# Low rank product in two pairs of PSUM banks, tile 1's rows copied first, attention norms in two parts, the last rows split over two engines

### What does this kernel compute?

```python
def bitlinear(x, w_latent):
    scale = clip(mean(abs(w_latent), axis=1), 1e-05, None)
    tern = clip(round(w_latent / scale), -1.0, 1.0)
    return x @ (tern * scale).T

def ffn(x):                       # w_fc 4096x1024, u 4096x16, v 16x1024
    h = bitlinear(x, w_fc) + gate * (x @ v.T @ fast_b.T @ u.T)
    r = maximum(h, 0.0)
    return bitlinear(r * r, w_proj)   # w_proj 1024x4096

x = x + layernorm(attention(layernorm(x)))   # mask leaves 516 rows of a batch with any key
x = x + layernorm(ffn(layernorm(x)))
```

### Which lines change?

The low rank products of odd units go into the two banks `pjp`, those of even units stay in `xp`, and TensorE waits for the cut two units back instead of one. The turned rows of tile 1 are copied by ScalarE at the start of step 33 instead of the end of step 34. The staging ring has 9 slots up to unit 48, 8 up to 56 and 7 behind that (before: 9 up to 57, then 6), and tile 1's column groups start at step 37 instead of 36, 16 of them by step 47 instead of 12 by step 46. The norms of attention (`ln`, `residual`) are cut in two: VectorE takes the statistics, then the next square, then applies the norm. The last 128 rows are scaled half on VectorE and half on ScalarE and stored by halves.

```diff
-NRING9 = 58
-SLOT = [n % NSLOT if n < NRING9 else (6, 7, 8, 0, 1, 2)[n - NRING9]
-        for n in range(NUNIT)]
+SLOT = [n % NSLOT for n in range(49)] + [5, 6, 7, 8, 0, 1, 2, 3,
+                                         6, 7, 8, 0, 1, 2, 3]
...
 SUMS = [[u for u in range(8, NUNIT)
-         if u - (8 if u < NRING9 else 6) == n] for n in range(NUNIT)]
+         if u - (8 if u < 49 else 7 if u < 57 else 6) == n] for n in range(NUNIT)]
...
-    CHUNKS[36 + 11 * c // 12 if c < 12 else 35 + c if c < 20 else 36 + c
+    CHUNKS[37 + 11 * c // 16 if c < 16 else 17 + 2 * c if c < 20 else 36 + c
            ].append(c)
...
-PLACE = {12: 49, 16: 50, 20: 58, 24: 63}
+PLACE = {12: 40, 16: 49, 20: 57, 24: 63}
...
@@ sync @@
-            after_norm2(NI - 1)
+            for half in range(2):
+                cols = slice(512 * half, 512 * half + 512)
+                sync.wait_ge(v_out, NI + half)
+                sync.dma_start(t_out[TOK - 128:TOK, cols], yy[1][:, cols]
+                               ).then_inc(d_out[1], 16)
...
@@ tensor @@
-                if i == NSUB + 3:
+                if i == NSUB:
                     te.wait_ge(v_lr, NFU)
...
+                if n > 1:
+                    te.wait_ge(v_lr, n - 1)
                 for half in range(2):
-                    if n > 0:
-                        te.wait_ge(v_lr, n)
-                    te.matmul(xh[half], uTs[0:16, c:c + 128],
+                    te.matmul((xh, pjb)[n % 2][half], uTs[0:16, c:c + 128],
...
             low_rank(0)
             turn(2)
+            low_rank(1)
             turn(3)
-            low_rank(1)
...
@@ scalar @@
+            rstd1(3)
             turned(2)
-            rstd1(3)
...
             for n in range(NUNIT):
+                if n == HCN + 1:
+                    for i in range(NSUB, 2 * NSUB):
+                        turned(i)
                 for hc in CHUNKS[n - 1] if n > 0 else ():
                     second(hc)
...
-                if n == HCN + 2:
-                    for i in range(NSUB, 2 * NSUB):
-                        turned(i)
...
             rstd2(NI - 1)
+            sc.wait_ge(a_y2, NI)
+            sc.wait_ge(v_nm, 1)
+            settled(sc.activation(nmean[:, 1:2], nmean[:, 0:1], AF.Copy,
+                                  scale=rs2[:, NI - 1:NI]))
+            sc.activation(yy[1][:, 512:1024], yy[1][:, 512:1024], AF.Identity,
+                          scale=rs2[:, NI - 1:NI],
+                          bias=nmean[:, 1:2]).then_inc(a_half, 1)
...
@@ vector @@
+            def last_rows(i):
+
+                ve.wait_ge(v_y2, i + 1)
+                ve.tensor_scalar(nmean[:, 0:1], mv2[:, 2 * i:2 * i + 1], -1.0,
+                                 None, ALU.mult).then_inc(v_nm, 1)
+                ve.wait_ge(d_xr[1], 16 * (i // 2 + 1))
+                ve.wait_ge(a_y2, i + 1)
+                settled(ve.tensor_scalar(yy[1][:, 0:512], yy[1][:, 0:512],
+                                         mv2[:, 2 * i:2 * i + 1],
+                                         rs2[:, i:i + 1],
+                                         ALU.subtract, ALU.mult))
+                for half in range(2):
+                    cols = slice(512 * half, 512 * half + 512)
+                    if half == 1:
+                        ve.wait_ge(a_half, 1)
+                    ve.tensor_tensor(yy[1][:, cols], yy[1][:, cols],
+                                     xr[1][:, cols], ALU.add
+                                     ).then_inc(v_out, 1)
...
                     ve.scalar_tensor_tensor(
                         below[n % 2][:], stg[SLOT[n]][:], nthr[:, c:c + 1],
-                        xp[:], ALU.is_lt, ALU.subtract).then_inc(v_lr, 1)
+                        (xp, pjp)[n % 2][:], ALU.is_lt,
+                        ALU.subtract).then_inc(v_lr, 1)
...
                 ve.bn_aggr(amv[0:n, 2 * g:2 * g + 2],
                            ast6[0:n, :]).then_inc(v_lst, 1)
-                ve.wait_ge(a_lrs, g + 1)
...
                 stats(g, lrow[0:n, :])
+
+            def ln_end(g):
+                n = GROWS[g]
+                ve.wait_ge(a_lrs, g + 1)
                 if g > 0:
                     ve.wait_ge(p_lt, g)
                 ve.tensor_scalar(lnb[0:n, :], lrow[0:n, :],
...
                 stats(g, y)
+
+            def residual_end(k, y, x):
+                n = y.shape[0]
+                g = NG + k
+                ve.wait_ge(a_lrs, g + 1)
                 settled(ve.tensor_scalar(y, y, amv[0:n, 2 * g:2 * g + 1],
...
             def attend_end(t):
                 q, s = divmod(t - T_QUAD, QSTEPS)
-                if 0 <= q < 4 and s in STEP_S:
+                if 0 <= t < NG:
+                    ln_end(t)
+                elif 0 <= q < 4 and s in STEP_S:
                     weights_of(4 * q + STEP_S[s])
+                elif t == T_NORM:
+                    residual_end(0, yA, xA)
+                elif t == T_NORM + 1:
+                    residual_end(1, yB[:], xB)
...
-            norm1(3)
+            stats1(3)
             cut(0)
+            apply1(3)
             cut(1)
...
-            norm2(NI - 1)
-            plus_x(NI - 1)
+            last_rows(NI - 1)
```

More of the change, by code:

```diff
@@ L135, in build_nc @@
         rs2 = sbuf("rs2", [128, NI], F32)
+        nmean = sbuf("nmean", [128, 2], F32)
         wsum = sbuf("wsum", [128, NUNIT], F32)
@@ L330, in build_nc @@
         v_out = sem("v_out")
+        v_nm = sem("v_nm")
+        a_half = sem("a_half")
         v_own = sem("v_own")
@@ L470, in _ @@
                         after_norm2(i + s)
-            after_norm2(NI - 1)
+            for half in range(2):
[3 more added lines that the diff above has]
+                               ).then_inc(d_out[1], 16)
             sync.wait_ge(d_out[0], 16 * (NI // 2))
-            sync.wait_ge(d_out[1], 16 * (NI // 2))
+            sync.wait_ge(d_out[1], 16 * (NI // 2) + 16)
         @block.gpsimd
@@ L1465, in row_scores, with residual @@
                                  ALU.mult).then_inc(v_pn, 1)
-            def residual(k, y, x):
+            def residual(k, y):
                 n = y.shape[0]
@@ L1494, in attend @@
                 elif t == T_NORM:
-                    residual(0, yA, xA)
+                    residual(0, yA)
                 elif t == T_NORM + 1:
-                    residual(1, yB[:], xB)
+                    residual(1, yB[:])
             stats1(0)
```

### Where does the old version spend its time?

How to read it: one execution, slowest core, us unless ns; L and a number is a source line. 1 busy time by engine, 2 the same in 40 slices (tenths; PEclk the granted TensorE clock), 3 DMA queues, 4 the chain that set the end, 5 groups by cost and what they waited for, 6 DMA issues and landing times.

```text
span 1085.6 us, 15004 instructions; the slowest of 8 cores (1078.3 to 1085.6 us)
## 1 busy us (share of the span) xinstructions
PE 1007.6 (93%) x4933; PEld 457.8 (42%) x4933; DVE 564.8 (52%) x817; ACT 362.4 (33%) x697; POOL 40.3 (4%) x97
## 2 busy tenths in 40 slices
PE   2789767999999899999999999999999989999997
PEld 1233233444444344544544444445444444444443
DVE  3877968744654553553445344633445354544333
ACT  4688787531002431134211341123310232014200
POOL 0101112000000000000000000000000000000000
PEclk9998889999999999999999999999999999999999
DMA  8799779841453314620445134522144301311021
GB/s 267 178 259 265 201 200 217 188 105 59 142 158 93 99 48 107 162 51 7 74 111 125 46 45 79 154 59 65 46 110 136 78 21 30 114 51 40 1 72 45
DMA packets 106223, 116.93 MB, mean 108 GB/s; under 512 B 82317, under 2 KB 82573, under 8 KB 106148
## 3 DMA queue, kind: packets, MB, share of 16 engines
q1 hardware_dynamic: 102180, 103.64, 36.9%
q0 software_dynamic: 3728, 12.25, 5.9%
q10 hardware_dynamic: 240, 0.07, 0.0%
HBM read 87.79 MB, written 17.31 MB: 97 GB/s over the span
## 4 chain that ended last, share of the span: by engine, by line
PE 81%; DVE 5%; DMA 5%; issue 4%; ACT 3%; SPq 1%; POOL 0%; ACTq 0%; DVEq 0%; POOLq 0%
PE pjp L635 37%; PE fcb L618 30%; PE pjp L618 3%; DVE below L1393 1%; PE xp L781 1%; PE xp L635 1%; PE xp L744 1%; PE pt L618 1%; PE fcb L635 1%; ACT rpp L1012 1%; PE xp L681 1%; DMA lrow<-ctx 1%; ACT absd L1052 1%; DMA stg<-wfc 1%; DMA r<-v 1%
## 5 line engine op out<-in xcount | busy, mean ns | idle before, releaser
L618 PE MATMUL fcb<-xnT,Sfc 128*128 128x512 bf16 x1792 | 408.0, 385 | 9.9 <-DVE r L1369 9.4
L635 PE MATMUL pjp<-Spj,r 128*128 128x512 fp8e4 x1664 | 366.8, 380 | 1.7 <-DVE r2b L1369 1.7
L618 PEld LDWEIGHTS fcb<-xnT,Sfc 128*128 128x128 bf16 x1792 | 172.2, 99 | 226.0 <-issue 34.4
L1369 DVE TENSOR_TENSOR r<-fcb,rpp 128x512 bf16<-128x512 f32 x192 | 131.3, 690 | 217.9 <-ACT rpp L1012 217.7
L635 PEld LDWEIGHTS pjp<-Spj,r 128*128 128x128 bf16 x1664 | 160.8, 98 | 195.9 <-issue 7.3
L1012 ACT ACTIVATE rpp<-fcb,hsc 128x512 f32<-128x512 f32 x192 | 130.4, 686 | 210.1 <-PE fcb L618 201.1
L975 ACT ACTIVATE lv<-mv,cvecs 128x1 f32<-128x1 f32 x64 | 18.8, 293 | 286.2 <-DVE mv L1342 206.5
L1332 DVE TENSOR_TENSOR xy<-pjp,oscb 128x512 f32<-128x512 f32 x60 | 41.3, 689 | 132.4 <-PE pjp L635 132.4
L635 PE MATMUL pjp<-Spj,r2b 128*128 128x512 fp8e4 x256 | 55.4, 379 | 0.0
L1337 DVE BATCH_NORM_STATS2 s<-xy 128x6 f32<-128x512 f32 x64 | 44.4, 694 | 9.4 <-DVE xy L1332 6.1
L618 PE MATMUL pjp<-xnT,Sfc 128*128 128x512 bf16 x176 | 41.9, 388 | 7.0 <-ACT xnT L992 3.7
(11 more groups left out here) (166 smaller groups left out, 681.5 us busy)
## 6 DMA issues: line engine op xcount, KB each, us to landing
out<-xy SPq DMA_DIRECT2D x32, 512.0 KB, 2.9
xy<-x SPq DMA_DIRECT2D x31, 512.0 KB, 4.5
xs<-x SPq DMA_DIRECT2D x25, 512.0 KB, 4.6
xy<-wfc SPq DMA_DIRECT2D x16, 512.0 KB, 5.8
xy<-wpj SPq DMA_DIRECT2D x15, 512.0 KB, 5.3
stg<-wfc SPq DMA_DIRECT2D x10, 512.0 KB, 6.4
stg<-wpj SPq DMA_DIRECT2D x9, 512.0 KB, 5.4
xs<-wpj SPq DMA_DIRECT2D x8, 512.0 KB, 5.0
```

Of the source, the lines that this page charges most:

```text
L618: mm = te.matmul(bank, s_fc[:, dci * HF + hc * 128:dci * HF + hc * 128 + 128], xnT[:, dci * TT:(dci + 1) * TT], start=(dci == 0), stop=(dc ...
L635: mm = te.matmul(dst, squares(j)[:, hc * TT + s * 128: hc * TT + s * 128 + 128], spj_even[:, hc // 2, hc % 2, half * 512:half * 512 + 512] ...
L1369: ve.tensor_tensor(squares(j)[:, hc * TT:(hc + 1) * TT], bank, rpp[n % 2][:], ALU.mult).then_inc(v_r2, 1)
```

### How long did it take before?

| | |
|---|---|
| time, median of 3 runs | 1091.73 us (1087.86 to 1093.29) |
| the profiled execution | 1087.22 us, span 1085.6 us |
| TensorE (PE) busy | 1007.6 us, 93% |
| VectorE (DVE) busy | 564.8 us, 52% |
| ScalarE (ACT) busy | 362.4 us, 33% |
| PE busy from 0 to 200 us | 144.0 us |
| PE busy from 200 to 300 / 300 to 400 us | 98.3 / 94.2 us |
| PE busy from 800 to 900 us | 94.0 us |
| PE busy from 1000 to 1060 / 1060 to 1086 us | 60.0 / 17.7 us |
| PE waiting at `fc` for the square on VectorE (L1369), 290 to 900 us | 9.4 us, 8 times, longest 2.3 |
| VectorE L1346, last norm's scaling, 128x1024 | 811 ns each |
| VectorE L1354, adding the rows, 128x1024 | 1224 ns each |
| store of 128 rows, issue to landing | 2.9 us |

### What did the forecast say?

The prediction took TensorE to bound the kernel, almost never idle behind 200 us. Its terms, -5.5 + 6 - 1 - 0.4, made about -1 us: 1090.5 us, range 1083 to 1097.

### Did it help?

New time over old: 0.9951, so close to no change.

The changed kernel took 1085.5 us (median of 15 runs, lowest 1083.04) against 1091.55 us for the kernel before (15 runs, lowest 1086.63); the ratio is 0.9951, with a 95% interval of 0.9934 to 0.9967, so it is about 5.3 us faster.

What follows compares the result with a forecast made beforehand.

Steps and rivals of the forecast that it cites:

- low rank product in two pairs of banks: Cutting of the weights: TensorE no longer waits for the cut just before, 14.1 us of waits; 2 us gained.
- tile 1's rows copied first: Cutting of the weights: takes up the 3.7 us wait for the copies, the relu wait in front grows; 1.5 us gained.
- new slots of the ring: End of the weights' staging ring: a seventh slot there gains 2 us.
- split norms, tiles 2 and 6: Attention's norms: 6 us lost in tile 2 by later row loads, about 1 us saved in tile 6.
- last rows on two engines: End of the kernel: scaling 512 columns instead of 1024 and storing half the bytes saves about 0.4 us.
- A step takes 10.7 us: Tile 2's norms: a step grows from 8.1 to 8.9 us to 10.7 us, over three to four steps.
- The way to a clearly faster kernel that the prediction named: Split norms don't hold up the row loads and the freed low rank product lets cuts run closer: near 1083 us.

### Why was the prediction right and where it was wrong?

The kernel got 5.3 us faster (ratio 0.9951, 0.9934 to 0.9967). The main cause of the gain is the new list of tile 1's first column groups, which the new slots for the weights make possible: 16 of the groups come by step 47 of the weights' cutting, where 13 did. The kernel before, with the slots and the list alone changed, took 1082.12 us, 0.9927 of its time, and 7.7 us off the mean span of its cores; with the slots alone it took 1091.27 us, 0.9991. The main cause that the gain isn't twice as large is the splitting of attention's norms: with them whole again, and all else as changed, the kernel took 1079.4 us, 4.9 us less in mean span.

| term | predicted, us | measured, us |
|---|---|---|
| low rank product in two pairs of banks | -2 | 0 alone (ratio 1.0001); -2.1 in mean span on top of the list and the rows, together with the new end |
| tile 1's rows copied first | -1.5 | about -1 (0.9927 without, 0.9914 with), not clear of the intervals |
| new slots of the ring | -2 | 0 to -1 (0.9991, 0.9970 to 1.0013) |
| list of column groups | not counted | -6.6 in mean span, on the new slots |
| split norms, tiles 2 and 6 | +6 and -1 | +4.9 together; by TensorE's waits for squares +4.5 and -1.5 |
| last rows on two engines | -0.4 | about -0.8 (7.8 to 7.0 us in two profiles), not tried alone |

Mean span is the mean of the 8 cores' spans, over a kernel's runs.

**The measured 1085.5 us lay within the range of 1083 to 1097 us but 5 us below the predicted 1090.5 us, because one term was missing.** The prediction spoke of 16 us that TensorE idles from 140 to 200 us and shared 5.5 us among the low rank product, the rows and the slots. It said nothing at all of the list of column groups, though the list decides what TensorE has to do in that time. In the kernel before, the groups behind the twelfth came one in each step of the cutting. Every second of these groups goes into a bank that VectorE must first empty by squaring the group before in it, and VectorE had two cuts (each 0.75 + 1.28 us) between one such square and the next. TensorE waited 1.70, 1.52 and 1.46 us in front of three single groups, and 2.56 us for the last weights. With the new list, and all else as changed, it was busy 19.0 us of the 20 from 160 to 180 us (mean of the cores), against 15.7. With the list and the slots alone the waits for squares from 140 to 200 us were gone. The chain of waits of the kernel before, from 135 to 195 us, held these column groups (31%), loads of weights into the ring (18%) and the cuts (7%). The answer was not to speed those up, but to have more work ready that doesn't hang on them.

**"I count 2 us" for the low rank product: off alone, though its reason was right.** The wait for the cut was a wait of 14.1 us in the profile, and it fell to about 4 us. But the next thing in TensorE's order, turning the low rank factor `u` that GpSimd scales, then took 13.8 us of waits instead of 7.8, since GpSimd scales a group of four weight units only when their sums are in. The kernel with the two pairs of banks alone took 1091.89 us (1.0001, 0.9983 to 1.0018). In the profiles of the three kernels that have the pairs beside the new list, tile 1's `proj` starts at 266.9 to 268.6 us, against 271.2 to 271.9 in the two without pairs; so some 3 us may come of them there. The timed ratios, 0.9903 with pairs and the new end against 0.9914 without, are too close to settle it, and why the pairs should help only beside the list was not tested.

**"2 us for the seventh slot at the end of the ring": wrong.** The loads into the ring did stand in the chain of waits before, and one more slot there changed next to nothing: with the new slots alone the kernel took 0.9991 of its time, and tile 1's `proj` started at 278.1 us, against 277.1. The chain passed through the ring, but TensorE's own list was what was too thin.

**"I count 1.5 us" for tile 1's rows: of the right size, as far as it can be told.** Between the kernel with the slots and the list and the one that copies the rows first as well, TensorE's waits for the last relu and for the copies fell from 10.0 us (6.5 + 3.5) to 7.9 us, each in one profile. The wait for the copies vanished, and the one in front of it grew, as the prediction said it would. The times, 0.9927 and 0.9914, differ by less than their intervals.

**"A step takes 10.7 us": right, and for the stated reason.** A step is the time from one norm's statistics to the next norm's; the prediction had it grow to 10.7 us, where it had been 8.1 to 8.9 us. The steps took 10.7 and 10.1 us. The norm's application now waits for a square. ScalarE does the relu of that square only behind the norm's deviation and a copy of 1.01 us, of the turned rows of the norm before. And the load of the next row block waits for the application. With two buffers for the rows and the norms still split, the square's wait for the relu was the same 2.28 us, but the steps took 8.1 us and the kernel 1076.65 us (0.9878, 0.9863 to 0.9894). So the reload is what costs. Without it the split kernel is ahead of the one with whole norms by 1.7 us of mean span (1074.0 to 1072.3). In tile 6, which the second buffer doesn't touch, the split takes 1.5 us off TensorE's waits; how the two share what is gained in tile 2 wasn't tried. The split's waits add up to 3.0 us of the 4.9 (4.5 - 1.5); a part of the rest stands in slower matmuls of the split kernel, whose granted clock from 300 to 400 us was 0.975, against 0.998 with whole norms (means of the cores).

In the changed kernel the chain of waits shows the loads of 128 rows (512 KB) that a step waits for. From issue to landing they took 4.2 to 4.5 us; two of them:

```profile
344.56 4.49 DMA lrow<-ctx
...
355.35 4.44 DMA lrow<-ctx
```

A whole norm takes 3.3 us from its statistics to the end of its application (366.41 to 369.68), which leaves 4.8 us of a step of 8.1 us for the load: about enough. A split norm takes 5.3 us (357.31 to 362.60 us in the kernel with two buffers) and leaves 2.8 us.

The Trainium skill, page "DMA: Bandwidth & Descriptors", section "Anatomy of one DMA — SWDGE (gpsimd) path", gives for a transfer started by GpSimd about 2 us fixed and the rest by 436 GB/s, which is an estimate of 3.2 us for this size; the trace shows 1.0 to 1.3 us more, and the measurement decides. Even by the page's figure the load would not have fitted into those 2.8 us.

**The way to a clearly faster kernel that the prediction named came out near the right time for wrong reasons.** The time was to be near 1083 us if the split norms didn't hold up the row loads and the freed low rank product let the cuts run closer. The norms did hold them up, and the two pairs of banks alone gained nothing; that 1085.5 us is near 1083 is luck.

### What carries over to other kernels?

When the main engine idles while data arrive at a fixed pace, ask first what independent work its program order gives it in that time. Moving a few pieces of work two or three steps ahead gained 6.6 us here, and taking away most of a wait of 14.1 us gained nothing by itself. Before moving an operation one place later, look for what its completion releases; here that was a load into a single buffer, and nearly half the gain of all the rest was lost there (4.9 of 10.9 us). A large wait in a profile is worth only what the next wait behind it in the same engine's order leaves.

### What did the runs show of the hardware?

A wait of TensorE can cost more than its length, and doesn't always. In the kernel with the new slots alone TensorE waited 2.17 us for a square, and the group of 8 matmuls behind it took 3.37 us, where such groups mostly take 1.89 us. The timeline of TensorE, and the busy time in two stretches, of that kernel:

```profile
183.62 1.89 PE L617 MATMUL pt<-xnT,Sfc 128*128 128x512 bf16 x8 [0.25 <-ACT rpp L1011]
187.69 3.37 PE L617 MATMUL pjp<-xnT,Sfc 128*128 128x512 bf16 x8 [2.17 <-DVE r2b L1368]
```

```profile
181.00:187.00 6.00, 3.77 (x16) 1.42 (x16) 4.38 (x6) 4.08 (x7) 0.39 (x2) 1.00 1.13 214
187.69:191.06 3.37, 3.37 (x9) 1.51 (x10) 3.16 (x4) 2.56 (x5) 0.00 (x0) 0.53 0.95 316
```

The granted clock of that group is 0.53 of full speed, about the lower level of 1.2 GHz out of 2.4; in the 6 us ahead of it TensorE was busy 3.77 us at the full clock. The fall cost about 1.5 us (3.37 - 1.89) on top of the wait.

The length of the wait alone doesn't tell whether the clock falls. In tile 2 of the changed kernel a group behind a wait of 3.39 us took 3.57 us on core 4, and on core 5 a group behind a wait of 3.27 us took 1.89 us:

```profile
350.37 3.57 PE L625 MATMUL fcb<-xnT,Sfc 128*128 128x512 bf16 x8 [3.39 <-DVE r L1402]
```

```profile
354.21 1.89 PE L625 MATMUL fcb<-xnT,Sfc 128*128 128x512 bf16 x8 [3.27 <-DVE r L1402]
```

From 300 to 400 us seven of the 8 cores of the changed kernel show a granted clock of 0.95 to 0.98, where all cores of the kernel before show 1.00. So part of what the longer steps cost TensorE stands in slower matmuls and not in its waits.
